# AdaLN attention and FFN on eight cores: the embedding loaded in three parts, x modulated by tile, second scores over all array groups, new orders

**Profile.** One profiled execution on the slowest core, in us unless ns is written; L12 is line 12 of the kernel. 1 busy time (PEld: TensorE's weight loads), 2 busy tenths in 40 slices (PEclk: granted clock), 3 DMA queues, 4 the chain that ended last, 5 costly groups with the idle time before them and its releaser, 6 DMA issues.

```text
span 106.2 us, 2528 instructions; the slowest of 8 cores (102.5 to 106.2 us)
## 1 busy us (share of the span) xinstructions
PE 87.1 (82%) x1008; PEld 75.4 (71%) x1008; DVE 71.3 (67%) x174; ACT 48.2 (45%) x102; POOL 33.5 (32%) x30
## 2 busy tenths in 40 slices
PE   0291599996919986599995899999999999999990
PEld 0291453625619764589785787899999999999990
DVE  0016895699999998992599998795880724076351
ACT  4034652232999959956907791229040026211100
POOL 3000003051069771035190051004893304431400
PEclk9999999999985999959999999999999999999999
DMA  2899950799101400001301121000240000003002
GB/s 49 250 216 284 314 223 10 179 279 379 51 0 43 155 9 0 0 6 25 123 0 38 67 70 35 0 0 6 99 99 0 6 0 3 0 0 103 2 0 99
DMA packets 6379, 8.56 MB, mean 81 GB/s; under 512 B 512, under 2 KB 4736, under 8 KB 6368
## 3 DMA queue, kind: packets, MB, share of 16 engines
q1 hardware_dynamic: 6368, 8.40, 25.9%
HBM read 7.35 MB, written 1.05 MB: 79 GB/s over the span
## 4 chain that ended last, share of the span: by engine, by line
PE 49%; DVE 29%; DMA 6%; issue 6%; ACT 5%; SPq 1%; DVEq 0%; ACTq 0%
PE b_banks L510 13%; PE gate_up_banks L510 9%; DMA xa<-in_x 6%; PE down_bank L742 6%; PE x_bank L742 5%; PE a_banks L497 5%; DVE rr L817 3%; DVE nw L814 3%; DVE mx L829 2%; DVE kp L400 2%; DVE z L831 2%; DVE qk L927 2%; PE b_banks L497 2%; PE a_banks L517 2%; ACT z L777 2%
## 5 line engine op out<-in xcount | busy, mean ns | idle before, releaser
L337 POOL TENSOR_TENSOR gl<-gu,gh 128x512 fp32r<-128x512 f32 x7 | 9.0, 1290 | 21.5 <-ACT gh L355 16.0
L346 POOL TENSOR_TENSOR wup_lo<-stage,wup_hi 128x1024 fp32r<-128x1024 f32 x2 | 4.8, 2397 | 12.6 <-ACT wup_hi L355 12.6
L981 DVE SCALAR_TENSOR_TENSOR gu<-th,b_banks 128x512 f32<-128x512 f32 x4 | 2.7, 682 | 6.1 <-PE b_banks L510 6.1
L788 ACT ACTIVATE th<-b_banks 128x512 f32<-128x512 f32 x4 | 2.4, 601 | 8.8 <-PE b_banks L722 8.8
L322 POOL TENSOR_TENSOR z<-z,ri 128x512 f32<-128x512 f32 x4 | 4.1, 1050 | 6.9 <-DVE ri L837 6.9
L527 PE MATMUL b_banks<-gu 128*128 128x16 f32 x8 | 2.4, 377 | 4.8 <-DMA th<-in_emb_in 4.8
L318 POOL TENSOR_TENSOR xm<-xm,shiftT 128x512 f32<-128x512 f32 x1 | 1.0, 1045 | 15.8 <-DVE xm L911 15.8
L840 DVE STREAM_TRANSPOSE pT<-z 128x512 f32<-128x512 f32 x8 | 5.4, 697 | 0.4 <-POOL z L322 0.2
L527 PEld LDWEIGHTS b_banks<-gu 128*128 128x128 f32 x8 | 2.1, 327 | 4.8 <-DMA th<-in_emb_in 4.8
L497 PE MATMUL a_banks<-wqk,xm 128*128 128x512 f32 x8 | 5.5, 853 | 0.0
L806 DVE TENSOR_SCALAR nw<-ssx 128x2 f32<-128x2 f32 x2 | 0.3, 169 | 7.6 <-ACT pT L763 7.5
(11 more groups left out here) (231 smaller groups left out, 328.9 us busy)
## 6 DMA issues: line engine op xcount, KB each, us to landing
stage<-in_w_downT SPq DMA_DIRECT2D x2, 512.0 KB, 4.8
stage<-in_w_upT SPq DMA_DIRECT2D x2, 512.0 KB, 8.3
stage<-in_qka SPq DMA_DIRECT2D x1, 528.0 KB, 7.9
xa<-in_x SPq DMA_DIRECT2D x2, 256.0 KB, 5.8
wqk<-in_w_qkv SPq DMA_DIRECT2D x1, 512.0 KB, 8.8
gu<-in_w_inT SPq DMA_DIRECT2D x1, 512.0 KB, 7.7
th<-in_w_inT SPq DMA_DIRECT2D x1, 512.0 KB, 8.8
kept<-vs SPq DMA_DIRECT2D x2, 256.0 KB, 3.1
```

Source lines behind the costliest of these rows:

```text
L337: eng.tensor_tensor(gl[:, c % 2], gu[:, c % 2], raw(gh[:, c % 2]), ALU.subtract).then_inc(f_lo[c % 2], 1)
L346: ins = eng.tensor_tensor(lo_ap, st, raw(hi_ap), ALU.subtract)
L788: act.activation(th[:, c % 2].rearrange("p c n -> p (c n)"), Gb[c % 2], ACT.Tanh, scale=0.5).then_inc(f_tanh, 1)
```

**Timings so far.**

| | before |
|---|---|
| median of 2 runs | 108.26 us (107.78 to 108.74) |
| profiled execution | 108.02 us, span 106.2 us on the slowest core |
| spans of the eight cores | 102.5 to 106.2 us |
| busy: PE (TensorE) | 87.1 us (82%) |
| busy: DVE (VectorE) | 71.3 us (67%) |
| busy: ACT (ScalarE) | 48.2 us (45%) |
| busy: POOL (GpSimd) | 33.5 us (32%) |
| chain that ended last | PE 49%, DVE 29%, DMA 6%, issue 6%, ACT 5% |

**Task.**

```python
# layer 1: condition-modulated attention over each sequence of 32 tokens, 16 heads of 16
scale, shift = split(emb @ W_emb + b_emb)
xn = rms_norm(x, g_norm) * (1 + scale) + shift
q, k, v = heads(xn @ W_qkv)
q, k = rms_norm(q, g_q), rms_norm(k, g_k)
o = softmax(q k^T / 4) v
r = o + o @ W_out
# layer 2: causal attention that only feeds a low-rank modulation, and a gated FFN
a = rmsnorm(r, ln1); attn = causal_attention(a, Wq, Wk, Wv) @ Wo
mod = 0.1 * tanh(attn @ A)
h = rmsnorm(r, ln2)
gate = silu(h @ W_in.T + mod * (h @ A) @ B)
x + r + (gate * (h @ W_up.T)) @ W_down.T
```

**Change tried.** The condition (`emb_c`), the scale columns (`emb_s`) and the shift columns (`emb_t`) of the embedding matrix are separate loads, and x of block 0 is loaded first. Twelve matmuls on zeros ("warm") stand among the first steps of TensorE. The transposes, the scale and the shift of x are done tile by tile, so that the first projection of a tile waits for its own tile; the shift of block 0 stays on DVE, in halves. In the second scores the place of a matmul is rotated by the sequence number, so that eight groups of the array are used in place of four; v's way through DRAM follows, with eight stores of half the size in place of four. All lists of steps are in a new order, and several steps stand on another engine: the low part of `in1` and of `down0`, `down1` on POOL, the high part of `down1` on DVE, `b0` and `in1` high on ACT, `in0` high on POOL, five of eight `f_lo` on DVE.

```diff
 SP_ORDER = [
-    ("load", "emb0"), ("load", "emb1"), ("load", "x0"), ("load", "x1"), ("load", "consts"), ("load", "qka"),
-    ("load", "w_qk"), ("load", "wout"), ("load", "w_v"), ("load", "wo_a"), ("load", "in1"), ("load", "down0"),
...
+    ("load", "x0"), ("load", "emb_s"), ("load", "emb_c"), ("load", "x1"), ("load", "emb_t"), ("load", "consts"),
+    ("load", "w_qk"), ("load", "qka"), ("load", "w_v"), ("load", "up0"), ("load", "up1"), ("load", "wo_a"),
...
 PE_ORDER = [
-    ("emb_shift", 0), ("emb_scale", 0), ("x_turn", 0), ("x_turn", 1), ("a_qk0", 0), ("a_qk1", 0), ("m_mm", 0),
-    ("a_qk0", 1), ("a_qk1", 1), ("a_turn1", 0), ("a_turn0", 0), ("a_v", 0), ("a_scores", 0), ("a_turn0", 1),
-    ("a_turn1", 1), ("v2_mm", 0), ("a_pv0", 0), ("a_pv1", 0), ("a_scores", 1), ("r_mm", 0), ("a_v", 1), ("r_turn", 0),
-    ("a_pv1", 1), ("a_pv0", 1), ("b_k", 0), ("r_mm", 1), ("b_q", 0), ("b_v0", 0), ("b_scores", 0), ("b_v1", 0),
-    ("r_turn", 1), ("f_up0", 0), ("b_k", 1), ("b_q", 1), ("b_v0", 1), ("b_scores", 1), ("b_pv", 0), ("b_v1", 1),
...
+    ("emb_scale", 0), ("warm", 1), ("warm", 2), ("warm", 6), ("warm", 3), ("warm", 4), ("warm", 0), ("emb_shift", 0),
+    ("x_turn", 0), ("warm", 5), ("a_qk0", 0), ("x_turn", 1), ("a_qk1", 0), ("a_qk0", 1), ("a_qk1", 1), ("a_turn1", 0),
+    ("a_turn0", 0), ("a_v", 0), ("a_scores", 0), ("m_mm", 0), ("a_v", 1), ("a_turn1", 1), ("a_turn0", 1),
+    ("a_pv1", 0), ("a_pv0", 0), ("a_scores", 1), ("r_mm", 0), ("a_pv0", 1), ("a_pv1", 1), ("v2_mm", 0), ("r_turn", 0),
+    ("r_mm", 1), ("b_k", 0), ("b_v0", 0), ("b_q", 0), ("b_v1", 0), ("b_scores", 0), ("r_turn", 1), ("f_up0", 0),
+    ("b_k", 1), ("b_q", 1), ("b_v0", 1), ("b_scores", 1), ("b_pv", 0), ("b_v1", 1), ("m_turn", 0), ("f_gate0", 0),
...
 DVE_ORDER = [
...
-    ("a_back1", 1), ("r_add", 0), ("r_rms_0", 1), ("r_rms_1", 1), ("r_rms_2", 1), ("r_rms_3", 1), ("r_rms_4", 1),
-    ("r_rms_5", 1), ("r_rms_6", 1), ("r_rms_7", 1), ("lo", "in1"), ("b_shift1", 0), ("r_lo", 1), ("b_shift0", 0),
-    ("r_add", 1), ("b_rowsum0", 0), ("b_rowsum1", 0), ("b_q_out", 1), ("b_flip0", 0), ("b_flip1", 0), ("lo", "b0"),
...
+    ("r_norm1", 0), ("r_norm0", 0), ("a_back0", 1), ("a_back1", 1), ("v2_lo", 0), ("r_lo", 0), ("r_add", 0),
+    ("r_rms_0", 1), ("r_rms_1", 1), ("r_rms_2", 1), ("r_rms_3", 1), ("r_rms_4", 1), ("r_rms_5", 1), ("b_v_out0", 0),
+    ("r_rms_6", 1), ("r_rms_7", 1), ("b_q_out", 0), ("r_add", 1), ("b_shift1", 0), ("r_lo", 1), ("b_shift0", 0),
+    ("b_rowsum1", 0), ("b_rowsum0", 0), ("b_q_out", 1), ("b_flip0", 0), ("b_flip1", 0), ("lo", "b0"), ("m_mul", 0),
...
 POOL_ORDER = [
-    ("warm_zero", 0), ("mt_zero", 0), ("x_shift", 1), ("hi", "down0"), ("v_ones", 0), ("lo", "up1"), ("hi", "in1"),
-    ("lo", "in0"), ("lo", "up0"), ("hi", "b0"), ("lo", "down0"), ("b_weigh0", 0), ("b_weigh1", 0), ("f_lo0", 0),
-    ("b_weigh1", 1), ("b_weigh0", 1), ("lo", "down1"), ("f_lo1", 0), ("f_lo2", 0), ("f_lo3", 0), ("f_lo0", 1),
-    ("f_lo1", 1), ("f_lo2", 1),
+    ("warm_zero", 0), ("x_shift0", 1), ("x_shift1", 1), ("lo", "up1"), ("lo", "up0"), ("hi", "in0"), ("mt_zero", 0),
+    ("lo", "in1"), ("lo", "in0"), ("b_weigh1", 0), ("b_weigh0", 0), ("lo", "down1"), ("b_weigh0", 1), ("lo", "down0"),
+    ("b_weigh1", 1), ("f_lo1", 0), ("f_lo3", 0), ("f_lo2", 1),
 ]
...
+                    rows = kept[n].rearrange("(c o s) (u x) -> o u s c x", o=2, s=S, u=4)
                     for j in range(4):
-                        sp.dma_start(vj[n][32 * j:32 * j + 32, :, :, :].rearrange("p b t r -> p b (t r)"),
-                                     kept[n].rearrange("(b s) (u x) -> u s b x", s=S, u=4)[j]).then_inc(v_moved[n], 16)
+                        for o in range(2):
+                            u = 2 * (j // 2) + (j + o) % 2
+                            sp.dma_start(vj[n][32 * j:32 * j + 32, o:4:2, :, :].rearrange("p c t r -> p c (t r)"),
+                                         rows[o, u]).then_inc(v_moved[n], 16)
...
                 elif name in ("a_qk0", "a_qk1"):
                     t = int(name[-1])
-                    after(pe, "x_shift", n)
+                    after(pe, "x_shift", n, t + 1)
...
                     def b_place(t, m, b, g):
-                        j = 2 * m + g
+                        j = 2 * m + (g + b) % 2
...
-                elif name == "x_scale":
+                elif name[:7] == "x_scale":
+                    t = int(name[-1])
                     dve.wait_ge(once["scale_cols"], 1)
-                    after(dve, "x_turn", n)
-                    sc = scaleT[:, :, n * SEQS:(n + 1) * SEQS]
-                    dve.tensor_tensor(by_seq(xm[n][:, :, :]), by_seq(by_k(X[n])),
-                                      sc.unsqueeze(3).to_broadcast([P, KT, SEQS, S]), ALU.mult).then_inc(done[name][n], 1)
+                    dve.wait_ge(done["x_turn"][n], TB * n + t + 1)
+                    sc = scaleT[:, :, n * SEQS + 4 * t:n * SEQS + 4 * t + 4]
+                    dve.tensor_tensor(tile_of(xm[n], t), by_seq(turned(n, t)),
+                                      sc.unsqueeze(3).to_broadcast([P, KT, 4, S]), ALU.mult).then_inc(done["x_scale"][n], 1)
```

More of the change, by code:

```diff
@@ L42 @@
     CONSTS += _width
-LOADS = ["emb", "consts", "w_qk", "w_v", "wout", "wo_a", "wv", "qka",
+LOADS = ["emb_s", "emb_t", "consts", "w_qk", "w_v", "wout", "wo_a", "wv", "qka",
          "in0", "in1", "up0", "up1", "down0", "down1", "b0"]
@@ L71 @@
 ]
-APART = ["x_norm", "x_shift", "a_v_out", "a_heads0", "a_heads1", "r_norm", "r_hi", "b_q_out", "b_k_out", "b_v_out0",
+APART = ["x_norm", "x_scale", "x_shift", "a_v_out", "a_heads0", "a_heads1", "r_norm", "r_hi", "b_q_out", "b_k_out", "b_v_out0",
          "b_v_out1", "b_weigh0", "b_weigh1", "m_out"]
 SP_ORDER = [
-    ("load", "emb0"), ("load", "emb1"), ("load", "x0"), ("load", "x1"), ("load", "consts"), ("load", "qka"),
-    ("load", "w_qk"), ("load", "wout"), ("load", "w_v"), ("load", "wo_a"), ("load", "in1"), ("load", "down0"),
-    ("load", "up1"), ("load", "wv"), ("load", "in0"), ("load", "up0"), ("load", "down1"), ("load", "b0"),
-    ("b_move", 0), ("b_move", 1), ("f_store0", 0), ("f_store1", 0), ("f_store0", 1), ("f_store1", 1),
+    ("load", "x0"), ("load", "emb_s"), ("load", "emb_c"), ("load", "x1"), ("load", "emb_t"), ("load", "consts"),
+    ("load", "w_qk"), ("load", "qka"), ("load", "w_v"), ("load", "up0"), ("load", "up1"), ("load", "wo_a"),
+    ("load", "wv"), ("load", "in0"), ("load", "down0"), ("load", "wout"), ("load", "down1"), ("load", "in1"),
+    ("load", "b0"), ("b_move", 0), ("b_move", 1), ("f_store1", 0), ("f_store0", 0), ("f_store0", 1), ("f_store1", 1),
 ]
 PE_ORDER = [
-    ("emb_shift", 0), ("emb_scale", 0), ("x_turn", 0), ("x_turn", 1), ("a_qk0", 0), ("a_qk1", 0), ("m_mm", 0),
[3 rows of a table removed]
-    ("r_turn", 1), ("f_up0", 0), ("b_k", 1), ("b_q", 1), ("b_v0", 1), ("b_scores", 1), ("b_pv", 0), ("b_v1", 1),
[4 rows of a table removed]
+    ("emb_scale", 0), ("warm", 1), ("warm", 2), ("warm", 6), ("warm", 3), ("warm", 4), ("warm", 0), ("emb_shift", 0),
[4 more added lines that the diff above has]
+    ("b_k", 1), ("b_q", 1), ("b_v0", 1), ("b_scores", 1), ("b_pv", 0), ("b_v1", 1), ("m_turn", 0), ("f_gate0", 0),
[4 rows of a table added]
 ]
 ACT_ORDER = [
[10 rows of a table removed]
[10 rows of a table added]
 ]
 DVE_ORDER = [
[3 rows of a table removed]
-    ("x_scale", 0), ("x_shift", 0), ("masks", 0), ("lo", "qka0"), ("own", 0), ("lo", "qka1"), ("x_scale", 1),
[16 rows of a table removed]
[22 rows of a table added]
 ]
 POOL_ORDER = [
[4 rows of a table removed]
[3 rows of a table added]
 ]
@@ L208, in bass_adaln_attention_ffn @@
         sq = [z[n][:, :, :, :].rearrange("p t h s -> p t (h s)") for n in range(NB)]
-        emb = gu[:, :, :, :].rearrange("p k c n -> p (k c n)")
-        embw = th[:, :, :, :].rearrange("p k c n -> p (k c n)")
+        flat_gu = gu[:, :, :, :].rearrange("p k c n -> p (k c n)")
+        flat_th = th[:, :, :, :].rearrange("p k c n -> p (k c n)")
+        w_emb = [flat[:, 0:KT * D].rearrange("p (k n) -> p k n", k=KT) for flat in (flat_gu, flat_th)]
+        condT = flat_gu[:, KT * D:KT * (D + B)].rearrange("p (k n) -> p k n", k=KT)
         wvn = vj[0][:, :, :, :].rearrange("p b t r -> p (b t r)").rearrange("p (k n) -> p k n", k=KT)
@@ L213, in bass_adaln_attention_ffn @@
         qka_raw = stage[2][:, :].rearrange("p (k n) -> p k n", k=KT)
-        raw_of = {"in0": embw, "in1": emb, "up0": stage[0][:, :], "up1": stage[1][:, :],
+        raw_of = {"in0": flat_th, "in1": flat_gu, "up0": stage[0][:, :], "up1": stage[1][:, :],
                   "down0": stage[2][:, 0:FF], "down1": stage[1][:, :], "b0": stage[0][0:96, :]}
@@ L250, in bass_adaln_attention_ffn @@
         warm_zero = sem("warm_zero")
-        o_divided = [sem(f"o_divided{t}") for t in range(TB)]
         x_loaded = [sem(f"x_loaded{n}") for n in range(NB)]
@@ L264, in bass_adaln_attention_ffn @@
         once = {name: sem(name) for name in ("emb_scale", "emb_shift", "scale_cols", "shift_cols", "cols", "g_col",
```

(71 more changed lines are left out.)

**Effect.** The kernel now needs 2.6% less time.

The changed kernel takes 0.974 of the time before (95% interval 0.967 to 0.981): against 108.18 us that is about 105.4 us, 2.8 us less. The profiled executions of the changed kernel (107.16 us, with a span of 105.4 us on its slowest core) and of the one without matmuls on zeros further on are among the longer ones that the ratios leave out, so their rows are read for durations, for what waits on what and by the median of the cores.

A forecast was written before the change was run, and what follows sets the result against it. From 66 us on the kernel was taken as bound by TensorE, so gains must come from starting that stretch earlier: 1.3 (start) + 1.5 (middle) + 0.7 (second scores) = 3.5 us, so 104.8 us, range 102.2 to 108.2 us.

The forecast's parts named there:

- the start: Up to the first attention: x about 1 us earlier, faster first projection; attention 2.5 us earlier, of which 1.3 us should survive.
- the rotation: Second scores: 64 matmuls took 1.88 us, with eight groups 1.16; block 1's stand on the chain, so 0.7 us.
- TensorE bounds the kernel from about 66 us on: Stretch from 66 us: TensorE busy 37.47 of 38.00 us, work unchanged, so gain must come from starting it earlier.
- Block 0's norm: In the middle: block 1's outputs now come ahead of block 0's norm, which costs some 2 us.
- the middle's other term: Block 1's norm step (3.35 us) freed of GpSimd, a gate-weight split (1.13 us) off VectorE, less some 2 us: 1.5 net.
- The strongest way to the other side: Second attention and gate: v's eight transfers and block 0's later norm stall TensorE before the FFN, about 110.5 us; slower 0.13.

**Why the prediction was right on the time and wrong at the start.**

The main cause: the second attention's score matmuls rotate over eight groups of the array in place of four, and v is handed over early enough that its eight transfers do not hold the weighed sum. With the rotation alone undone the changed kernel took 1.015 of the time before, not 0.974; in times, 108.1 us against some 105.4. And the kernel before with the rotation, an earlier hand-over of v and two steps of GpSimd later (1.002 with those alone) took 0.982. An earlier v without the rotation is not enough, as the kernel with the rotation undone hands v over early too. What the many other new orders, the loads and the start add beyond 0.982 is not told apart from nothing in the slowest core's time, since the intervals (0.973 to 0.991 and 0.967 to 0.981) overlap.

One thing that the other orders do change is TensorE's granted clock. In the profiled execution of the kernel before it fell to 0.5, the lower of the two levels (1.2 in place of 2.4 GHz), once or twice on every core between 30 and 49 us; in that of the changed kernel one core of eight shows this. The slowest core before, then the slowest of the changed kernel (stretch, its us, busy us of TensorE's matmuls and weight loads, VectorE, ScalarE and GpSimd; the third figure from the end is the mean granted clock):

```profile
38.00:44.00 6.00, 4.18 (x20) 3.21 (x20) 5.59 (x17) 4.65 (x12) 2.24 (x1) 1.00 0.00 0
44.00:50.00 6.00, 5.67 (x85) 5.26 (x85) 4.45 (x11) 4.00 (x7) 2.40 (x1) 0.72 0.01 3
```

```profile
38.00:44.00 6.00, 3.40 (x83) 2.53 (x72) 5.76 (x17) 3.18 (x9) 4.04 (x4) 1.00 0.79 202
44.00:50.00 6.00, 3.60 (x29) 2.80 (x20) 3.60 (x12) 5.03 (x10) 2.73 (x2) 1.00 0.03 9
```

Where five of eight cores had such a fall between 43 and 49 us (the kernel before with two steps of GpSimd later), the stretch from block 0's norm to the first gate product took them 23.1 to 23.3 us, against 22.2 on the other three: about 1 us. The fall is not undone by the rotation or the earlier v, with which every core of the profiled execution shows it, and the changed kernel without its matmuls on zeros still has it on only three cores of eight. So it goes with the remaining orders and loads; which of them was not tried. Averaged over the cores, the changed kernel's spans are 1.2 us shorter than those with only the rotation, the earlier v and GpSimd's steps later (101.7 and 102.9 us), but the slowest cores are only 0.2 us apart (103.5 and 103.7 us).

- The time: 104.8 us was forecast, in a range of 102.2 to 108.2 us, and 0.974 of 108.18 us is 105.4 us. The direction and the size were right; the terms behind it were so only in part. By the medians of the profiled cores, 0.65 us were lost at the start where 1.3 were to be won, the rotation gave 1.6 us for 0.7, and some 0.7 us are left for the rest of the middle (an estimate: 3.9 us that the stretch from block 0's norm to the first gate product shrank, less the rotation's 1.6 and less 1.6 that this norm came later) for 1.5. That is 1.7 us for 3.5, while the slowest core's time fell by 2.8: that the total came so close is in part luck.
- That TensorE bounds the kernel from about 66 us on and that the gain must come from an earlier start of that stretch: right. From the first gate product to the last product TensorE took 35.58 us before and 35.78 us after, by the medians of the cores, and the first gate product came at 64.31 in place of 66.03 us.
- The first step that failed is the start. The forecast was 1.3 us won there, since the matmuls on zeros would bring the full clock to the first projection and x would come by tile. Block 0's output projection came 0.65 us later (37.21 to 37.86). The zero matmuls stood ahead of the shift's matmuls of the embedding and held the projection up: without them it started 1.9 us earlier (12.16 in place of 14.02). What they gave back is less: the projection's eight matmuls took 5.5 us with them and 6.3 without. The full rate from the projection's start on, which the forecast counted on, came on no core of the changed kernel's profiled execution: on its slowest core the weight loads still stood 0.85 us apart, against 0.43 us later on, so at half the rate, although the granted clock of that stretch reads 1.00. With the same start it did come on three cores of eight both in the kernel with the rotation undone and in that with two loads swapped: there the first four matmuls took 1.98 us, and 2.7 to 3.8 on all other cores, with the matmuls on zeros or without. Leaving them out bought nothing that the times tell from noise: 0.982 (0.964 to 1.000), against 0.974 with them.
- Block 0's norm was expected to lose 2 us to block 1's outputs; the stretch ahead of it grew by 1.6 us (5.48 to 7.08). About right.
- The rotation was mis-sized: 0.7 us was counted, for block 1 alone. On the chain of the kernel before, block 0's scores do not stand, as VectorE's norm of block 1 and its work behind that end later; on the changed kernel's chain both blocks' scores do. Each block's 64 matmuls went from about 1.9 to 1.1 us, and undoing the rotation put 0.8 us back in each: 1.6 us. The stretch from block 0's norm to the first gate product shows it too: 18.6 us with the rotation and 20.2 without, on the cores that have no other wait there. The Trainium skill, "TensorEngine Tiling (Array Packing)", section "Tiling Modes", says that the array in 64 x 32 tiles makes eight tiles, which work independently; this trace agrees, with 1.95 us for 64 such matmuls over four of them and 1.16 us over eight.
- Of the middle's other term, 1.5 us, a part rested on the last step of block 1's norm, 3.35 us on VectorE while GpSimd worked. The reading of the wait was right, its worth was not: with GpSimd's two steps moved away in the kernel before, the step took 0.16 us and the time was 1.002 of that before. Only four of eight cores had that wait. It cost them some 1.4 us (24.6 to 24.7 us from block 0's norm to the first gate product, where the clock fell too, against 23.1 to 23.3 with the fall alone), and the slowest core's time did not follow.
- The strongest way to the other side was that v's eight transfers hold up the weighed sum. In the changed kernel they do not, as its new order sends v off earlier. In the old order with the rotation they did: waits of 1.28 and 1.32 us on the slowest core, and a time of 1.011. So that mechanism was real, and the new order is what keeps it away.

Open: undoing the rotation costs the average core 1.5 us and the slowest 2.9 us (103.5 to 106.4). The metric is the slowest of eight cores, and why that one gains more than the average was not settled. A fallen clock is a part of it at most: in the four executions with the rotation undone the slowest core's mean granted clock was 0.97, 1.00, 0.98 and 0.98.

**What to carry to other kernels.**

A layout that speeds up an engine is priced together with the transfers that feed it: count what issuing more, smaller transfers takes (eight took 3.6 us, four 1.8 us), and send the data off that much earlier, or the new wait takes the gain back. A wait seen on the slowest core's chain may be worth nothing in the kernel's time once it is removed, so it is tried alone before it is counted. The granted clock is compared stretch by stretch too, since an order of steps can change it. Filler work for TensorE belongs where no needed matmul stands behind it.

**What was new about the hardware.**

- GpSimd's steps can hold VectorE off for longer than one of them. In the kernel before, on its slowest core:

```profile
52.62 1.03 POOL L357 CAST b<-stage 96x1024 fp32r<-96x1024 f32 x1 [3.40 <-DMA stage<-in_b_rows]
```

```profile
53.62 2.40 POOL L346 TENSOR_TENSOR wdn_lo<-stage,wdn_hi 128x1024 fp32r<-128x1024 f32 x1
```

The VectorE step of two elements per partition that began at 52.69 ended at 56.04, just behind the second of these (53.62 + 2.40 = 56.02), and not between the two. On all four cores with the long step it began 0.06 to 0.2 us behind the first of them; on the other four, where it began ahead of that one, it took 0.16 us. The Trainium skill, "SBUF — State Buffer", section "SBUF: two separate sides", tells of a pair of ports that the two engines share under an exclusive lock for a whole instruction; this trace agrees with the lock, and VectorE waited here through two of GpSimd's instructions in a row. How the lock passed between them no row shows.

- In the changed kernel TensorE was busy from 6.54 to 13.88 us on the slowest core (the embedding's small matmuls, those on zeros, transposes), and the projection that started at 14.13 us still ran at half the rate. On the eight cores its first four matmuls took 2.7 to 3.8 us, where the next four took 2.07 us on the slowest core. The closer spacing of the weight loads sets in between 15.8 and 18.7 us, and in the kernel before, without matmuls on zeros, between 16.2 and 18.6 us. With the same start and the same matmuls on zeros, six of sixteen cores in two other profiled executions had the closer spacing from the projection's start on (1.98 us for four matmuls); on no core of a kernel without them did these four take less than 2.9 us.

- The granted clock can fall in the middle of a kernel that keeps TensorE busy for most of the time: to a mean of 0.72 between 44 and 50 us on the slowest core before, with the engine busy for 4.18 of the 6 us ahead of that. In the changed kernel it was busy for 3.40 of the same 6 us, and the clock stayed at 1.00.
